# Sparse rank stages of a sorting network: another layout, merged operations, and who copies the kept positions

**Profile.** One profiled execution on the slowest core, in us unless ns is written; L12 is line 12 of the kernel. 1 busy time (PEld: TensorE's weight loads), 2 busy tenths in 40 slices (PEclk: granted clock), 3 DMA queues, 4 the chain that ended last, 5 costly groups with the idle time before them and its releaser, 6 DMA issues. The chain is left out here.

```text
span 32598.3 us, 522374 instructions
## 1 busy us (share of the span) xinstructions
PE 26112.8 (80%) x175347; PEld 11892.7 (36%) x175348; DVE 29043.6 (89%) x32774; ACT 21326.7 (65%) x31791; POOL 15496.0 (48%) x9076
## 2 busy tenths in 40 slices
PE   3888888888888888888888888888888888873364
PEld 3555533333333333333333333333333333332364
DVE  6888859999999999999999999999999999997744
ACT  2777777777777777777777777777777777760010
POOL 0000028888888888888888888880000000003510
PEclk8999999999999999999999999999999999996555
DMA  2000000000000000000000000000000000000103
GB/s 87 2 2 2 2 18 6 6 7 7 7 7 12 7 7 6 7 7 7 7 13 6 7 7 6 7 7 6 11 6 6 7 6 6 6 5 13 12 11 129
DMA packets 651263, 396.25 MB, mean 12 GB/s; under 512 B 424844, under 2 KB 604048, under 8 KB 646160
## 3 DMA queue, kind: packets, MB, share of 16 engines
q1 hardware_dynamic: 337746, 311.41, 3.0%
q0 software_dynamic: 290304, 22.40, 1.1%
q10 hardware_dynamic: 20288, 25.70, 0.2%
HBM read 196.48 MB, written 162.34 MB: 11 GB/s over the span
## 5 line engine op out<-in xcount | busy, mean ns | idle before, releaser
L1328 ACT ACTIVATE z<-psum 128x1024 f32<-128x1024 f32 x14208 | 14119.6, 1026 | 3874.4 <-PE psum L1106 2531.0
L1433 POOL DMA_INDIRECT sorted_d<-word_s,place_s x8192 | 14521.6, 1773 | 2646.6 <-issue 2476.6
L1106 PE MATMUL psum<-z,net 64*64 64x512 f32 x103424 | 13524.6, 616 | 2673.1 <-ACT z L1328 2440.0
L1287 DVE TENSOR_TENSOR arena<-arena 128x1536 f32<-128x1536 f32 (+17 forms) x6016 | 11641.9, 1935 | 1194.4 <-ACT arena L1370 598.6
L1288 DVE TENSOR_TENSOR arena<-arena 128x1536 f32<-128x1536 f32 (+17 forms) x6016 | 11633.6, 1934 | 0.0
L1106 PEld LDWEIGHTS psum<-z,net 64*64 64x64 f32 x103424 | 3114.0, 132 | 11895.5 <-issue 11880.4
L1584 POOL DMA_INDIRECT arena<-table_d,arena x752 | 900.6, 1198 | 8297.3 <-issue 7812.2
L1370 ACT ACTIVATE arena<-arena 128x2048 f32<-128x2048 f32 (+15 forms) x5632 | 3221.9, 573 | 987.6 <-DVE arena L1288 543.4
L931 ACT ACTIVATE arena<-cst,arena 128x128 bf16<-128x128 f32 x8320 | 2633.5, 389 | 607.6 <-PE psum L859 509.7
L1113 PE MATMUL psum<-z,net 64*128 64x512 f32 x8192 | 2052.7, 637 | 557.0 <-ACT z L1328 548.9
L1427 POOL DMA_DIRECT2D word_s<-words_d x64 | 37.7, 589 | 4796.3 <-issue 4663.8
(11 more groups left out here) (217 smaller groups left out, 18509.7 us busy)
## 6 DMA issues: line engine op xcount, KB each, us to landing
sorted_d<-word_s,place_s POOLq DMA_INDIRECT x8192
y_d<-ys SPq DMA_DIRECT2D x256, 256.0 KB
arena<-y_d SPq DMA_DIRECT2D x64, 1024.0 KB, 5.6
arena<-in_x SPq DMA_DIRECT2D x34, 512.0 KB, 5.2
x<-in_x SPq DMA_DIRECT2D x65, 256.0 KB
xnt_d<-arena SPq DMA_DIRECT2D x32, 512.0 KB, 3.1
hk_d<-arena SPq DMA_DIRECT2D x32, 512.0 KB, 4.3
arena<-hk_d SPq DMA_DIRECT2D x4, 4096.0 KB
```

The costliest lines, as they stand in the source:

```text
L1106: last = nc.tensor.matmul(psum[n * HALF:(n + 1) * HALF, 2 * s + r, :], b.net[rr, at:at + HALF], flat[rr, n * BANK:(n + 1) * BANK], start=T ...
L1287: nc.vector.tensor_tensor(hi_out, hi_in, lo_in, ALU.max)
L1328: last = nc.scalar.activation(flat, bank, ACT.Abs)
L1433: pool.indirect_dma_start(out=b.sorted_d[:, :], out_offset=bass.IndirectOffsetOnAxis(ap=place_s[:, s, j:j + 1], axis=0), in_=word_s[:, s, ...
```

**Starting point.**

| | before |
|---|---|
| time, median of 3 | 32390.15 us |
| profiled execution, its own time | 32599.99 us |
| profiled execution, span | 32598.3 us |
| VectorE (DVE) busy | 29043.6 us, 89% |
| TensorE (PE) busy | 26112.8 us, 80% |
| ScalarE (ACT) busy | 21326.7 us, 65% |
| GpSimd (POOL) busy | 15496.0 us, 48% |
| mean granted TensorE clock | 0.932 |

**Computes.**

```python
corr = jnp.einsum('bmf,bnf->bmn', x3, x3) / F
s = -jnp.sort(-corr, axis=-1)
ranks = jnp.round(jnp.linspace(1.0, M - 1, NB_POOLS)).astype(jnp.int32)   # M = 4096, NB_POOLS = 256
pooled = jnp.take(s, ranks, axis=-1)
...
x = x + _L0_conv_ref(_ln_c(x))
t = t + _L0_ffn_ref(_ln_t(t), ...)
```

**Change tried.** In the last four stages the runs are ordered by residue modulo 16. Stage k = 8 reads the natural order and writes position q to place (q mod 16) * 256 + q // 16; stages 4 and 2 read and write that layout, and stage 1 reads it. In stages 8, 4 and 2 several runs go into one operation where their residues are equally spaced, as a pattern of runs by length, which may compute positions that nobody needs. VectorE copies the few kept positions itself, and ScalarE's copies for these stages are gone, with the waits of both sides for each other there.

```diff
-N_CARRIED = sum(1 < k < p or (k == 1 and 2 * p < M) for p, k in STAGES)
 SPARSE = 4
 N_FULL = N_STAGES - SPARSE
+N_CARRIED = sum(k < p for p, k in STAGES[:N_FULL])
 FIRST_MERGE = sum(p == WIRES for p, _ in STAGES)
...
 def kept_before(s):
 
-    return sum(1 < k < p or (k == 1 and 2 * p < M) for p, k in STAGES[:s])
+    return sum(k < p for p, k in STAGES[:min(s, N_FULL)])
...
@@ -310,24 +310,72 @@
             n = 1
             while q + STEP * n in at:
                 n += 1
-            out.append((q, n))
+            out.append((q % STEP, q // STEP, q // STEP + n - 1))
     return out
 
 
+def together(runs, k, other):
+
+
+    steps = {b[0] - a[0] for a, b in zip(runs, runs[1:])} or {0}
+    if len(steps) > 1 or min(steps) < 0 or len({(r + other) // STEP for r, _, _ in runs}) > 1:
+        return None
+    best = None
+    for apart in range(0, 80) if len(runs) > 1 else [0]:
+        first = min(lo - n * apart for n, (_, lo, _) in enumerate(runs))
+        length = max(hi - n * apart for n, (_, _, hi) in enumerate(runs)) - first + 1
+        inside = all(k <= (first + n * apart + m) * STEP + r < M - k
+                     for n, (r, _, _) in enumerate(runs) for m in (0, length - 1))
+        if inside and (best is None or length < best[5]):
+            best = (runs[0][0], min(steps), first, apart, len(runs), length)
+    return best
+
+
+WORTH = 48
+
+
+def operations(positions, k, other):
+
+    left, out = sorted(runs_of(positions), key=lambda run: run[1:]), []
+    while left:
+        best = ([left[0]], together(left[:1], k, other), 0)
+        for step in range(1, STEP):
+            for taken in range(2, len(left) + 1):
+                runs = [left[0]]
+                for run in left[1:]:
+                    if len(runs) < taken and run[0] == runs[-1][0] + step:
+                        runs.append(run)
+                way = together(runs, k, other) if len(runs) == taken else None
+                if way:
+                    extra = way[4] * way[5] - sum(hi - lo + 1 for _, lo, hi in runs)
+                    gain = WORTH * (len(runs) - 1) - extra
+                    if gain > best[2]:
+                        best = (runs, way, gain)
+        out.append(best[1])
+        left = [run for run in left if run not in best[0]]
+    return out
...
-    need, out = set(RANKS), {}
+    need, larger, smaller, kept = set(RANKS), {}, {}, {}
     for k in [1 << n for n in range(SPARSE)]:
         compared_ = [q for q in need if k <= q < M - k]
-        larger = [q for q in compared_ if q // k % 2]
-        smaller = [q for q in compared_ if q // k % 2 == 0]
-        out[k] = (runs_of(larger), runs_of(smaller))
-        need = need - set(compared_) | set(larger) | {q + k for q in larger} | set(smaller) | {q - k for q in smaller}
-    return out
-
-
-SPARSE_RUNS = sparse_stages()
+        larger[k] = {q for q in compared_ if q // k % 2}
+        smaller[k] = set(compared_) - larger[k]
+        kept[k] = need - set(compared_)
+        need = (kept[k] | larger[k] | {q + k for q in larger[k]} | smaller[k] | {q - k for q in smaller[k]})
+    return larger, smaller, kept
+
+
+LARGER, SMALLER, KEPT = sparse_stages()
+SPARSE_OPS = {k: (operations(LARGER[k], k, k), operations(SMALLER[k], k, -k)) for k in (8, 4, 2)}
+RANK_OPS = [[together([run], 1, 0) for run in runs_of(kind[1])] for kind in (LARGER, SMALLER)]
+TOP = 1 << (SPARSE - 1)
+assert all(RANKS.index(q) == q // STEP for q in RANKS) and KEPT[1] == {M - 1} and KEPT[2] <= KEPT[TOP]
+
+BROUGHT = {8: sorted(KEPT[8]), 4: sorted(KEPT[4] - KEPT[2]), 2: []}
 
 
...
-            def strided(view, q, n):
-                return view[:, :, q:q + STEP * (n - 1) + 1:STEP]
+            def covered(view, op, shift, by_residue):
+
+
+                residue, step, first, apart, runs, length = op
+                at = first * STEP + residue + shift
+                if by_residue:
+                    at, across, along = at % STEP * D + at // STEP, step * D + apart, 1
+                else:
+                    across, along = step + apart * STEP, STEP
+                if runs == 1:
+                    return view[:, :, at:at + along * (length - 1) + 1:along]
+                across = max(across, 1)
+                v = view[:, :, at:at + (runs - 1) * across + along * (length - 1) + 1]
+                return bass.AP(v.tensor, v.offset, [v.ap[0], v.ap[1], [across, runs], [along, length]])
+
+            def place(q):
+                return q % STEP * D + q // STEP
 
             def sparse(i, s, k, after_first):
 
-                source = both[(s - 1) % 2]
+                source, target = both[(s - 1) % 2], both[s % 2]
                 if s == N_FULL:
                     for g in range(2):
                         dve.wait_ge(sorted_[g], (i + 1) * N_FULL)
+                        dve.wait_ge(carried[g], i * N_CARRIED + kept_before(s))
                 else:
                     dve.wait_ge(tailed, i * SPARSE + (s - N_FULL))
-                for g in range(2):
-                    dve.wait_ge(carried[g], i * N_CARRIED + kept_before(s))
                 if k == 1 and after_first:
                     dve.wait_ge(tn_turned, i)
-                for runs, other, op in zip(SPARSE_RUNS[k], (k, -k), (ALU.max, ALU.min)):
-                    for q, n in runs:
-                        target = strided(both[s % 2], q, n) if k > 1 else pooled[:, :, RANKS.index(q):RANKS.index(q) + n]
-                        last = nc.vector.tensor_tensor(target, strided(source, q, n), strided(source, q + other, n), op)
-                if k == 1:
-                    last = nc.vector.tensor_copy(pooled[:, :, D - 1:D], source[:, :, M - 1:M])
+                for ops, other, op in zip(RANK_OPS if k == 1 else SPARSE_OPS[k], (k, -k), (ALU.max, ALU.min)):
+                    for runs in ops:
+                        to = pooled[:, :, runs[2]:runs[2] + runs[5]] if k == 1 else covered(target, runs, 0, True)
+                        last = nc.vector.tensor_tensor(to, covered(source, runs, 0, k < TOP),
+                                                       covered(source, runs, other, k < TOP), op)
+                for q in [M - 1] if k == 1 else BROUGHT[k]:
+                    at, to = place(q) if k < TOP else q, place(q)
+                    last = nc.vector.tensor_copy(pooled[:, :, D - 1:D] if k == 1 else target[:, :, to:to + 1],
+                                                 source[:, :, at:at + 1])
                 last.then_inc(tailed, 1)
...
             def carry(i, s, g):
                 p, k = STAGES[s]
-                if s <= N_FULL:
-                    act.wait_ge(sorted_[g], i * N_FULL + s)
-                else:
-                    act.wait_ge(tailed, i * SPARSE + (s - N_FULL))
+                act.wait_ge(sorted_[g], i * N_FULL + s)
                 act.wait_ge(carried[g], i * N_CARRIED + kept_before(s))
                 first = LO if s < FIRST_MERGE else 0
                 nc.scalar.activation(carried_over(half[s % 2][g][:, first:M], p, k),
...
                 for s, (p, k) in enumerate(STAGES):
                     ticks = ticks_of(s)
                     for g in range(2):
-                        if k < p and s < N_STAGES - 1:
+                        if k < p and s < N_FULL:
                             carry(i, s, g)
                         middle = len(ticks) // 2
                         for tick in (ticks[middle:] if g else ticks[:middle]):
```

**Effect.** Change in run time: -1.7%.

The kernel after takes 31844.91 us (median of 4 runs, 31831.11 to 31848.88) against 32390.23 us before (4 runs, 32388.24 to 32410.70): ratio 0.9829, 95% interval [0.9812, 0.9847]. That is 545 us, or 8.5 us in each of the 64 passes.

A forecast was written before the change was run, and what follows sets the result against it. VectorE and the ScalarE-TensorE loop were taken to pace each other; with 8.8 us and about 8 us relieved, 7.8 us for each of 64 passes, about 500 us, gave 31,890 us, range 31,760 to 32,120 us.

The forecast's parts named there:

- The sum: Whole kernel: 7.8 us saved in each of 64 passes, about 500 us, ending near 31,890 us.
- ScalarE's gain: ScalarE at the tail: gets back its 6.8 us wait and six short copies, together about 8 us a pass.
- both sides pace each other, and both are relieved by nearly the same: VectorE and the ScalarE-TensorE loop wait in turn; VectorE regains 8.8 us a pass, ScalarE about 8 us.
- VectorE's tail, 14.8 us forecast: VectorE's last four stages with handoffs: 23.6 us before, about 14.8 us after, 8.8 us back in each pass.
- the stage k = 8, forecast to lose operations only: Tail's first stage: still reads 16 apart, only loses operations, about 8.1 us with the added copies.
- The stages k = 4, 2 and 1: Tail's contiguous stages: 1.1 ns a column, about 0.07 us an operation, some 2.8, 1.6 and 1.6 us.
- That TensorE's clock might give half back: TensorE: its clock or its own chain gives back half the gain, ending at 32,120 us.
- The strongest way to the other side: Tail: patterns of several runs cost about twice per column, merging adds columns; 32,580 us; slower by over 0.2% given 0.04.

The follow-up runs named there:

- second profile: The unchanged kernel before, profiled once more: 32374.24 us in one execution.

**Why the prediction came out right, and which of its steps did not hold.**

**The main cause.** ScalarE executes in order, and before the change its short copies for the last four sorting stages (the tail) stood ahead of the evacuations of PSUM that the next pass's front needs. It therefore waited in each of 64 passes, 6.8 us until VectorE had finished the stage k = 8 and 2.06 us ahead of that until the last full stage was done, and the front of the next pass was late by that. Giving the copies to VectorE removed the hold. With the copies moved alone, in the old layout and without merging, the kernel took 31934.6 us, 455 of the 545 us; with the new layout too, and still without merging, 31837.3 us, which is all of it. With the hold put back into the changed kernel by short copies of constants, which VectorE does not wait for, it took 32464.6 us, more than before; with the same copies but no hold, 31832.9 us. So the hold makes a difference of 632 us.

**The sum.** Forecast were 7.8 us in each pass, 500 us, and 31,890 us in a range of 31,760 to 32,120 us. Measured: 8.5 us, 545 us and 31844.9 us. The forecast took ScalarE's gain as its limit, the 6.8 us wait and six short copies, about 8 us. The wait was as read, 6.8 us in each pass. The step that failed is the rest of this term: the duration of the six copies was worth nothing that can be measured, as six short operations put back into ScalarE's stream without waits left the time at 31832.9 us. What filled the sum in their place is a second wait that the forecast left out, 2.06 us of ScalarE at its copies for the stage k = 8, until VectorE had done the last full stage; ScalarE's waits for VectorE's full stages went from 3.7 us in a pass (115.6 us over 31.1 passes) to 1.9 us. The two waits together, 8.85 us, stand beside 8.5 us measured. That the total came so near is in part luck, as one term too many and one too few nearly made up for each other.

**That both sides pace each other, and both are relieved by nearly the same.** This step was only half right. The forecast counted 8.8 us for VectorE (a shorter tail and no 5.04 us wait in it) and 8 us for ScalarE as equal reliefs of one loop. The runs show them unequal. With ScalarE held, a tail of VectorE that is nearly 7 us shorter (15.9 instead of 22.7 us) is worth nothing: VectorE then waits 5.5 us in a pass for the front and 12.2 us for ScalarE's copies at full stages, where it had waited 2.1 and 8.1 us. With ScalarE free, the layout's 2.3 us on VectorE gave 1.5 us, and 4.35 us more, by leaving out half of the stage k = 8, gave only 1.0 us. VectorE was busy for 90% of the span, and yet a microsecond of its work was worth less than a microsecond of ScalarE's wait.

**VectorE's tail, 14.8 us forecast, was 16.1 us.** The term that was mis-sized is the stage k = 8, forecast to lose operations only and to take 8.1 us with its copies; it took 8.88 + 0.39 us. Merging took it from 22 to 10 operations but added 658 columns that nobody needs, at 1.7 ns each, and so gave back more than the operations had cost. Without merging the stage took 8.55 us and the kernel 31837.3 us, the same as with it. The stages k = 4, 2 and 1 were forecast at 2.8, 1.6 and 1.6 us and took 3.16, 1.76 and 1.70 us, copies not counted; that contiguous columns cost no more than 1.1 ns held, at 1.04 ns, and 0.07 us for each operation is what the two kernels show for the stage k = 8 ((658 x 1.71 ns - 0.33 us) / 12 = 0.07 us).

**That TensorE's clock might give half back.** It did not happen: the mean granted clock was 0.937 before (second profile) and 0.941 after. Half of 500 us given back would moreover end at 32,140 us; the forecast had 32,120 us.

**The strongest way to the other side.** It had patterns of several runs in one operation at twice the price for each column, and the kernel at 32,580 us. They cost the same as single runs: 1.71 ns where the reads are 16 apart, against (658 - 434) / (292 - 162) = 1.72 ns in single runs of the kernel without merging, and 1.04 ns where they are contiguous. The half of it that came true is that merging adds columns.

**What stays open.** Which of ScalarE and TensorE limits the freed loop was not tried; after the change each still waits for the other by turns. How a shorter stage 8 passes on a quarter of its gain was not followed through the passes.

**What to carry to other kernels.**

An instruction of an in-order engine that waits for another engine holds everything behind it. Before shortening a busy engine, look at which waits stand in the queue of the engine that feeds it: here five tiny copies taken over by the busiest engine were worth 455 us, while merging the 22 operations of its longest sparse stage into 10 was worth nothing. The share of time that an engine is busy does not say what a microsecond of its work is worth. When operations are merged over gaps, price the added elements at the rate of that very stage, here 1.7 ns a column where the reads were 16 apart and 1.04 ns where they were contiguous.

**What the runs showed of the hardware.**

Reads of 4-byte elements 16 apart cost VectorE 1.7 ns a column, also where the write was contiguous; making only the write contiguous changed little (672 ns for 292 columns before, 658 ns with the layout). A step of two elements, on both sources and on the write, costs nothing that is seen: the full stage at k = 1, 2,046 columns, took 2287 ns, as the stages with long contiguous runs (2282 ns for 2,048 columns).

GpSimd's scatter, whose instructions run beside about the first 70% of the passes, took 1787 ns an instruction in the mean before and 2062 ns after. The rows are those of the scatter before (second profile) and after (shortest, median and longest in ns; first and last start in us):

```profile
L1433 POOL DMA_INDIRECT sorted_d<-word_s,place_s x8192: 966/1831/53422, 4656.9 to 22143.6; - x200
```

```profile
L1495 POOL DMA_INDIRECT sorted_d<-word_s,place_s x8192: 969/1830/158897, 4670.1 to 24411.6; - x200
```

The median did not move; the mean rose by a few very long instructions, of which those over 5 us came to 829 us before (64 of them) and 3303 us after (87). The mean was 2006 and 2067 ns in the merged kernel with ScalarE held and with the six free ScalarE operations, 1792 and 1769 ns in the two kernels without merging, and 1754 ns in the merged kernel that leaves out half of the stage k = 8. The last instructions came later for it, and no time depends on it here: the kernels with 1769 and 2067 ns took 31837.3 and 31832.9 us. The cause was not looked for.
